# The shared expert's down products in quarters, spread over the search rounds and the gaps of the ranks stage

## What was changed

The 64 down products of the shared expert (32 quarters of a group of 512 tokens, each two chunks of the hidden width) are placed anew. One quarter is done in each of steps 3 to 14, a second one in steps 13 and 14. Two follow step 15, one more follows when the last but one gelu is there, two stand between the counts of the ranks and the matmuls that need `equal_taken`, one stands behind each of the look-ups 0 to 4, and eight behind them all. Groups get banks and hidden tiles of their own. The product on GpSimd for the last group waits until both scans are done (`rank_dve` 6).

```diff
+        KEPT = 3
+        halves_k = [shid[:, k, :, :] for k in range(2)]
+        halves_hid = [hid[:, 0, 2:4, :], hid[:, 1, 0:2, :], hid[:, 1, 2:4, :]]
+        halves_eo = [eo[:, 2 * k:2 * k + 2, :, :].rearrange("p k t d -> p k (t d)") for k in range(2)]
+        shid_of = (halves_k[0], halves_k[1], halves_hid[0], halves_hid[1], halves_hid[2], halves_eo[0], halves_eo[1],
+                   halves_k[0])
+        OUT_BANK = (5, 7, 5, 7, 1, 2, 3, 4)
+        def quarters_of(step):
+            mine = [((step - 3) // 4, (step - 3) % 4)] if 3 <= step < 3 + 4 * KEPT else []
+            return mine + ([(KEPT, step - 13)] if step in (13, 14) else [])
...
-            with pool.Fori(0, NG // 2) as h:
...
+            for g in range(NG):
+                if g == NG - 1:
+                    pool.wait_ge(rank_dve, 6)
+                for c in range(SC):
+                    pool.wait_ge(sh_gelu, SC * g + c + 1)
+                    pool.wait_ge(sh_up, SC * g + c + 1)
+                    nc.gpsimd.tensor_tensor(shid_of[g][:, c, :], sgelu[:, c, :], sup[:, c, :],
+                                            ALU.mult).then_inc(sh_hid, 1)
...
-            def out_half(g, a):
...
+            def out_quarter(g, j):
+                pe.wait_ge(sh_hid, SC * (g + 1))
+                if j == 0 and 2 <= g <= KEPT:
+                    pe.wait_ge(sh_out_copied, g - 1)
+                for c in range(SC):
+                    last = nc.tensor.matmul(bank[OUT_BANK[g]][:, j * D:(j + 1) * D],
+                                            shid_of[g][:, c, j * P:(j + 1) * P], sd[:, c, :],
+                                            start=c == 0, stop=c == SC - 1)
+                if j == 3:
                     last.then_inc(sh_out_done, 1)
...
-                    if g >= 1:
-                        out_half(g - 1, c)
...
+                    for of, j in quarters_of(SC * g + c):
+                        out_quarter(of, j)
...
+            out_quarters(3, 2, 4)
+            pe.wait_ge(sh_gelu, SC * NG - 1)
+            out_quarters(4, 0, 1)
             pe.wait_ge(rank_dve, 6)
+            pe.wait_ge(sh_out_copied, KEPT + 1)
...
+            out_quarters(4, 1, 3)
             pe.wait_ge(rank_dve, 11)
...
-            for n in range(AHEAD + 1):
-                look_up(n)
-            shared(NG)
...
+            look_up(0)
+            out_quarters(4, 3, 4)
+            look_up(1)
+            pe.wait_ge(sh_gelu, SC * NG)
+            out_quarters(5, 0, 1)
+            look_up(2)
+            out_quarters(5, 1, 2)
+            look_up(3)
+            out_quarters(5, 2, 3)
+            look_up(4)
+            out_quarters(5, 3, 4)
+            pe.wait_ge(sh_up, SC * NG)
+            out_quarters(6, 0, 4)
+            out_quarters(7, 0, 4)
+            pe.wait_ge(sh_out_copied, 5)
             turn_tokens(0)
+            pe.wait_ge(sh_out_copied, NG)
...
+            def keep_out(g):
+                act.wait_ge(sh_out_done, g + 1)
+                nc.scalar.activation(hsum[:, 4 * g:4 * g + 4, :],
+                                     bank[OUT_BANK[g]][:, :].rearrange("p (j d) -> p j d", d=D),
+                                     ACT.Copy).then_inc(sh_out_copied, 1)
...
-            shared(NG)
+            for g in range(KEPT + 1, NG):
+                keep_out(g)
             tokens_hi(0)
```

More of the change, by code:

```diff
@@ L851, in _, with out_quarters @@
             pe.wait_ge(consts_ready, 2)
-            def out_half(g, a):
[L855 to L863, removed]
+            def out_quarter(g, j):
[7 more added lines that the diff above has]
+                if j == 3:
                     last.then_inc(sh_out_done, 1)
+            def out_quarters(g, lo, hi):
+                for j in range(lo, hi):
+                    out_quarter(g, j)
             def sum_counts(i):
@@ L878, in shared @@
                         nc.tensor.transpose(bank[0][:, 0:E], least_wide[0:E, :], ident[0:E, 0:E]).then_inc(rank_pe, 1)
[L879 to L888, removed]
-                    if g >= 1:
-                        out_half(g - 1, c)
+                    cols = slice(512 * g, 512 * g + 512)
+                    need(pe, sh_gelu, SC * (g - 1) + c + 1)
+                    nc.tensor.matmul(bank[1 + c][:, :], sg[:, c * P:(c + 1) * P], xT[:, cols],
+                                     start=True, stop=True).then_inc(sh_gate_done, 1)
+                    need(pe, sh_up, SC * (g - 1) + c + 1)
+                    nc.tensor.matmul(bank[3 + c][:, :], su[:, c * P:(c + 1) * P], xT[:, cols],
+                                     start=True, stop=True).then_inc(sh_up_done, 1)
+                    if SC * g + c < DIGITS:
+                        sum_counts(SC * g + c)
+                    for of, j in quarters_of(SC * g + c):
+                        out_quarter(of, j)
             for g in range(NG):
                 shared(g)
+            out_quarters(3, 2, 4)
+            pe.wait_ge(sh_gelu, SC * NG - 1)
+            out_quarters(4, 0, 1)
             pe.wait_ge(rank_dve, 6)
+            pe.wait_ge(sh_out_copied, KEPT + 1)
             for i, a in enumerate((above_sum, equal_sum)):
@@ L1117, in shared @@
             def shared(g):
[L1118 to L1130, removed]
+                for c in range(SC):
+                    if SIGNED <= SC * g + c < DIGITS:
+                        count_signs(SC * g + c)
+                    act.wait_ge(sh_gate_done, SC * g + c + 1)
+                    need(act, sh_hid, SC * (g - 1) + c + 1)
+                    nc.scalar.activation(sgelu[:, c, :], bank[1 + c][:, :], ACT.Gelu).then_inc(sh_gelu, 1)
+                    act.wait_ge(sh_up_done, SC * g + c + 1)
+                    nc.scalar.activation(sup[:, c, :], bank[3 + c][:, :], ACT.Copy).then_inc(sh_up, 1)
+                    for of, j in quarters_of(SC * g + c - 1):
+                        if j == 3:
+                            keep_out(of)
+            def keep_out(g):
[3 more added lines that the diff above has]
+                                     ACT.Copy).then_inc(sh_out_copied, 1)
             for g in range(NG):
                 shared(g)
+            keep_out(KEPT)
             def weights_hi(n):
```

## The computation

```python
scores = jax.nn.softmax(logits, axis=-1).T
topk_weight, topk_idx = jax.lax.top_k(scores, C)      # C = 512 tokens for each of 16 experts
xg = flat_x[topk_idx]
h = jax.nn.gelu(einsum('ecd,eid->eci', xg, Wg)) * einsum('ecd,eid->eci', xg, Wu)
eo = jnp.einsum('eci,edi->ecd', h, Wd) * topk_weight[..., None]
flat_out = jnp.zeros_like(flat_x).at[topk_idx.reshape(-1)].add(eo.reshape(-1, d))
sg = hidden_states @ Sg.T
su = hidden_states @ Su.T
shared = jax.nn.gelu(sg) * su @ Sd.T                  # 128 -> 256 -> 128 for all 4096 tokens
return flat_out + shared
```

## The kernel as it stood

| what | value |
|---|---|
| time, median of 3 runs | 399.22 us (396.76 to 399.54) |
| profiled execution: time, span | 395.4 us, 393.6 us |
| busy share PE, DVE, ACT, POOL | 80%, 64%, 43%, 66% |
| chain that ended last | POOL 32%, PE 31%, issue 15%, DVE 10%, DMA 8% |
| GpSimd's indirect writes L642 x64 | 88.4 us busy, 1381 ns each |
| GpSimd's indirect gathers L622 x64 | 68.7 us busy, 1074 ns each |
| sums of counts L870 of rounds 2 and 14 | start at 118.44 us and 153.88 us |
| last shared product on GpSimd (L610) | at 158.08 us, 1.97 us; the one before took 1.27 us |
| first gather, last indirect write end | 167.38 us, 363.63 us |
| granted clock | 1.00 from 119 to 158 us, 0.50 from 161 to 174 us, 0.99 from 174 to 176 us |

### Profiler output for the unedited kernel

How to read it: one execution, slowest core, us unless ns; L and a number is a source line. 1 busy time by engine, 2 the same in 40 slices (tenths; PEclk the granted TensorE clock), 3 DMA queues, 4 the chain that set the end, 5 groups by cost and what they waited for, 6 DMA issues and landing times.

```text
span 393.6 us, 6466 instructions
## 1 busy us (share of the span) xinstructions
PE 313.7 (80%) x1843; PEld 218.7 (56%) x1843; DVE 252.8 (64%) x755; ACT 167.8 (43%) x416; POOL 261.5 (66%) x321
## 2 busy tenths in 40 slices
PE   3979799996489999368999999869699939961930
PEld 1967588885426666155776677536566616640410
DVE  5843476665686666757666667838577716677493
ACT  2743577675156876215333444323133313310074
POOL 4436688778433443177778787888877878778085
PEclk9998999998579999669999999989879978995995
DMA  8600123322269999133445395946838682566816
GB/s 240 222 28 15 42 70 119 107 97 88 87 102 400 402 403 409 44 106 107 134 130 119 134 323 158 342 99 199 268 52 320 139 292 42 134 192 202 257 32 182
DMA packets 47278, 67.30 MB, mean 171 GB/s; under 512 B 12624, under 2 KB 33104, under 8 KB 47248
## 3 DMA queue, kind: packets, MB, share of 16 engines
q1 hardware_dynamic: 39200, 57.16, 42.6%
q0 software_dynamic: 7680, 8.92, 11.2%
q10 hardware_dynamic: 368, 0.86, 0.7%
HBM read 37.30 MB, written 25.43 MB: 159 GB/s over the span
## 4 chain that ended last, share of the span: by engine, by line
POOL 32%; PE 31%; issue 15%; DVE 10%; DMA 8%; ACT 3%; POOLq 1%; SPq 0%; ACTq 0%; DVEq 0%
POOL ffn_plane L642 15%; POOL xg L622 9%; PE bank L860 4%; PE bank L882 3%; PE bank L885 3%; PE bank L962 3%; DMA xg<-token_table,idx 3%; DMA ffn_plane<-eo,place 2%; PE bank L996 2%; DMA x_sb<-in_x 2%; POOL rstd L596 2%; PE bank L938 1%; PE bank L939 1%; PE bank L940 1%; PE bank L727 1%
## 5 line engine op out<-in xcount | busy, mean ns | idle before, releaser
L642 POOL DMA_INDIRECT ffn_plane<-eo,place x64 | 88.4, 1381 | 20.0 <-issue 18.6
L622 POOL DMA_INDIRECT xg<-token_table,idx x64 | 68.7, 1074 | 26.5 <-issue 17.1
L1150 ACT ACTIVATE gelu<-bank 128x512 f32<-128x512 f32 x64 | 38.2, 597 | 83.9 <-PE bank L940 81.7
L962 PEld LDWEIGHTS bank<-w_down,hid 128*128 128x128 f32 x512 | 59.1, 192 | 6.1 <-issue 4.8
L962 PE MATMUL bank<-w_down,hid 128*128 128x128 f32 x512 | 60.3, 276 | 1.8 <-issue 1.7
L1534 DVE TENSOR_TENSOR hid<-gelu,bank 128x512 f32<-128x512 f32 x64 | 43.9, 686 | 20.7 <-PE bank L940 20.4
L938 PE MATMUL bank<-xgT_hi,w_gu_hi 128*128 128x512 f16 x128 | 50.8, 397 | 1.5 <-DVE xgT_lo L1508 1.5
L939 PE MATMUL bank<-xgT_lo,w_gu_hi 128*128 128x512 f16 x128 | 50.8, 397 | 0.0
L940 PE MATMUL bank<-xgT_hi,w_gu_lo 128*128 128x512 f16 x128 | 50.5, 395 | 0.0
L610 POOL TENSOR_TENSOR early<-early 128x512 f32<-128x512 f32 x16 | 21.0, 1315 | 35.3 <-ACT early L1126 35.3
L1508 DVE TENSOR_TENSOR xgT_lo<-bank,xgT_hi 128x512 f16<-128x512 f32 x16 | 11.1, 692 | 26.0 <-ACT xgT_hi L1145 26.0
(11 more groups left out here) (244 smaller groups left out, 684.0 us busy)
## 6 DMA issues: line engine op xcount, KB each, us to landing
ffn_plane<-hid SPq DMA_DIRECT2D x16, 1024.0 KB, 16.3
w_gu<-in_w_experts SPq DMA_DIRECT2D x16, 512.0 KB, 5.0
xT<-ffn_plane SPq DMA_DIRECT2D x16, 512.0 KB, 6.2
early<-ffn_plane SPq DMA_DIRECT2D x14, 512.0 KB, 6.5
w_down<-in_w_experts SPq DMA_DIRECT2D x16, 256.0 KB, 2.9
x_sb<-in_x SPq DMA_DIRECT2D x8, 256.0 KB, 5.0
xT_now<-xT SPq DMA_DIRECT2D x16, 128.0 KB, 2.0
token_table<-xr SPq DMA_DIRECT2D x16, 128.0 KB, 1.9
```

Source lines behind the costliest of these rows:

```text
L622: nc.gpsimd.indirect_dma_start(out=xg[:, k, t, :], out_offset=None, in_=table[:, :], in_offset=bass.IndirectOffsetOnAxis(ap=idx[:, n, t:t ...
L642: nc.gpsimd.indirect_dma_start(out=planes[plane_of(n)][:, :], out_offset=bass.IndirectOffsetOnAxis(ap=place[:, n, t:t + 1], axis=0), in_=e ...
L962: last = nc.tensor.matmul(made, hid[:, k, c, t * P:(t + 1) * P], w_down[:, k, c * P:(c + 1) * P], start=c == 0, stop=c == IC - 1)
L1150: nc.scalar.activation(gelu[:, c % 2, :], bank[2 + c % 2][:, :], ACT.Gelu, scale=1.0 / W_UP).then_inc(gelu_done, 1)
```

## On the chip

Faster: a run takes 1.3% less time than it did.

The kernel after takes 393.60 us (median of 4 runs, 392.59 to 394.48) against 399.38 us before (median of 4, 396.76 to 401.54). The ratio is 0.9871, with a 95% interval of 0.9826 to 0.9916: about 5.2 us less by the ratio, 5.8 us by the medians. The profiled execution took 393.98 us, its span is 392.2 us. The profiled execution of before (395.4 us) is quick for its kernel, so the two spans show only 1.4 us of this. Every ratio here is formed from fast runs, those within 1.5% of the quickest of their kernel, so where one run is very quick it can leave out half of the others, and the medians, which are of all runs, are the fairer comparison.

What follows compares the result with a forecast made beforehand. TensorE was taken to pace the search, and GpSimd's back-to-back indirect DMAs the stage from the first gather on. Terms 5.7 + 1.2 - 0.3 + 0.4 = 7.0 us, 6.5 taken: 392.7 us, range 389.5 to 396.

Steps and rivals of the forecast that it cites:

- The search saves 5.7 us, as TensorE and VectorE nearly meet: Search rounds: with one quarter TensorE needs some 2.45 us against VectorE's own 2.3 us; 5.7 us saved in all.
- The round behind sum 2: In the search, the round following the sum of counts of round 2: some 0.7 us saved.
- the ten rounds behind it: In the search, rounds 3 to 12: 0.5 us saved in each.
- the last: At the end of the search, rounds 13 and 14: nothing saved.
- The scan without GpSimd's product saves 1.0 us and `above` 0.2 us: Ranks stage: with GpSimd's product behind both scans, the `equal_sum` scan falls from 2.22 to 1.2 us; `above` saves 0.2 us.
- GpSimd's two products then cost VectorE's small steps 0.3 us: Ranks stage: GpSimd's two delayed products fall on VectorE's small steps, losing 0.3 us.
- Part of the ranks stage may run at 2.4 GHz, as TensorE idles less, 0.4 us: Ranks stage: TensorE idles less, so part may run at 2.4 GHz, 0.4 us less.
- The nine quarters behind look-up 4 cost 1 to 4 us against the gathers, and the slack absorbs it: Before the first expert: nine quarters take 4.5 us (8.1 at half clock) against 3.75; its output's 5 us queue wait absorbs the delay.
- The end moves with the first gather: From first gather to last write: GpSimd issues indirect DMAs back to back, 0.30 us between, so an earlier start carries through.
- The way to no gain: First experts: at half clock, nine quarters and four copies push experts 0 to 2 past the slack; 4 to 5 us returned, 397.5 us.

## Afterwards

### Why the prediction was right, and where a step missed

The time, 393.6 us, was forecast as 392.7 us, and the main cause was the one named. **The main cause is the shorter search round.** TensorE set the pace of the search with half a group's down products in each round; with a quarter the twelve rounds from the sum of counts of round 2 to that of round 14 (sum 2 to sum 14) take 29.66 us in place of 35.44 us, which is 5.78 of the 6.35 us by which the first gather comes earlier. Put back by doing each quarter of steps 3 to 12 twice, TensorE's work made that span 33.84 us and the kernel 396.3 us; three times over it made them 38.44 us and 400.2 us. The first of these gives back 4.18 of the 5.78 us; the rest is taken up in the first point below. With nothing of the change in the kernel before but the wait of GpSimd's last two products for the scans, the span stayed at 35.44 us, the first gather at its place (49.08 us after sum 2, 48.94 us before) and the time at 398.7 us (399.3 us before).

Point by point:

- *The search saves 5.7 us, as TensorE and VectorE nearly meet:* right in mechanism, 5.78 us. The round was forecast at 2.45 us and took 2.41. That the two meet was shown by leaving nine of the quarters out: the rounds without one took 2.34 to 2.37 us, with TensorE idle ahead of the sum. The terms were less exact than their total, which was partly luck. A quarter saves 0.99 - 0.55 = 0.44 us of TensorE's work and not 0.50. The round behind sum 2 saved 0.19 us (0.7 forecast), the ten rounds behind it 5.42 us (5.0 forecast), the last 0.17 us (nothing forecast). Where TensorE stood ready and idle VectorE still waited 0.40 us for its sum, where 0.2 to 0.3 us was put in.

  The ten rounds saved more than ten times 0.44 us because of ScalarE, which the prediction left out. In the kernel before the rounds took 2.83 and 3.07 us by turns. In every second one ScalarE waited for the finished half, copied the bank out (L1129), and only then counted; its count ended at 130.13 us, and only then were the weights of the sum loaded (PEld):

```profile
...
128.59 0.60 ACT L1129 ACTIVATE xn<-bank 128x512 f32<-128x512 f32 x1 [0.52 <-PE bank L860]
...
129.31 0.72 ACT L1114 ACTIVATE signs<-by_expert,below 128x512 bf16<-128x512 f32 x1
...
129.94 0.19 ACT L1114 ACTIVATION_READ_ACCUMULATOR signs<-by_expert,below 128x1 f32 x1
...
130.24 0.30 PEld L870 LDWEIGHTS bank<-count,same_expert 128*128 128x128 f32 x2 [0.80 <-DVE hits L1391]
130.27 0.36 PE L870 MATMUL bank<-count,same_expert 128*128 128x7 f32 x2
...
```

  In the rounds between, the weights came in time, beside the up product, and the sum took 0.12 us of the chain in place of 0.35. Six late sums are 1.4 us of the 35.44. In the kernel after a bank is copied once in four rounds, and such a round takes 2.44 us in place of 2.39. With each quarter of steps 3 to 12 done twice TensorE's work there was that of before, but the copies stayed at one in four rounds, and the span was 1.6 us short of 35.44: 0.36 us of this is the round behind sum 2, which holds no down product any more (2.57 us against 2.93), and the other 1.2 us are about what the late sums cost. No run moved the copy alone; that part is read from the traces.
- *The scan without GpSimd's product saves 1.0 us and `above` 0.2 us:* right, 1.37 us for the stretch.
- *GpSimd's two products then cost VectorE's small steps 0.3 us:* this step failed; they cost 1.44 us. I took the products for a light load beside small instructions. The trace shows that an instruction waits for the whole of a product: the two products ran from 154.86 to about 156.1 us and from there to 157.35 us, `wanted_here` took 0.61 us in place of 0.17 and ended at 156.16, and `equal_taken`, 0.69 us alone, was on its row for 1.70 us and ended at 157.89. `equal_before`, which reads one operand from PSUM, took its usual 0.17 us at 155.34 us, inside the first product. With the wait for the scans taken out of the kernel after, the two fell to 0.17 and 0.69 us, the scan went back to 2.22 us, and the matmuls that need `equal_taken` started 8.96 us after sum 14, where with the wait it is 9.06 us; the kernel took 394.6 us (391.3 to 395.3), which its scatter does not tell from 393.6. So the wait, expected to bring 0.9 us, brings nothing. The Trainium skill, page "SBUF — State Buffer", section "Who interferes with whom", says that a VectorE instruction with two SBUF inputs contends with a GpSimd instruction that reads SBUF, and that one with at most one SBUF input, outside the 2-port modes, does not. The rows agree, the held ones being those with both operands in SBUF.
- *Part of the ranks stage may run at 2.4 GHz, as TensorE idles less, 0.4 us:* the gain came, 0.64 us, but the reason given is not shown. The three matmuls of 512 columns came at a granted clock of 1.00 (158 to 159 us) where before they came at 0.50. It is no sure gain: with the quarters done twice, the same matmuls ran at 0.50 again, after the same idle time of TensorE (1.88 us), and with three times at 1.00.
- *The nine quarters behind look-up 4 cost 1 to 4 us against the gathers, and the slack absorbs it:* right, at the low end. They took 4.73 us in the chain (4.5 us forecast at full clock, 8.1 us at half), the granted clock rising to 0.82 over 165 to 168 us. The first expert started 9.80 us after the first gather, 8.78 us before: 1.02 us. GpSimd's first write followed the last gather at 188.38 us with its usual 0.30 us of issue, so it waited for no expert:

```profile
...
187.14 0.94 POOL L632 DMA_INDIRECT xg<-token_table,idx  x1 [0.30 <-issue]
188.38 1.01 POOL L652 DMA_INDIRECT ffn_plane<-eo,place  x1 [0.30 <-issue]
...
```

- *The end moves with the first gather:* right as a tendency, not one for one. Over seven kernels whose first gather lies 41.7 to 51.4 us after sum 2 the medians rise by 0.8 us for each us. GpSimd's 128 indirect DMAs follow each other with 0.30 us of issue between them (the longest gap after the change was 0.61 us), but how long each is held varies, and their stage took 195.6 to 200.2 us in the profiled executions. The lead of the kernel after in its profiled execution was 5.94 us at its first write and still 6.04 us at 282 us, then fell to 2.29 us by the start of the last write, mostly in steps of 0.4 to 1 us on issues that were held. That comparison is with a quick execution of before (395.4 us, where the 19 later runs of that kernel took 396.39 to 402.07 us), so it shows no loss by the change: the medians differ by 5.8 us.

The sum was 7.0 us, of which 6.5 was taken with no reason given; at the first gather 6.35 us were there. The miss of 1.1 us on the contention was made up in part by the scans (0.2) and by the clock (0.2). The way to no gain, experts late enough for GpSimd to wait, did not occur.

What stays open: why the stage behind the first gather is 195.6 us in one profiled execution and 200 us in another. Executions of the kernel before alone lie up to 7 us apart. The held issues depend on where VectorE's long instructions fall against GpSimd's, which was seen but not forecast, and no run changed it by itself.

### What to carry to other kernels

Where two engines hand a small result to and fro and one of them has filler work between, read the other's idle time in a round: it is what thinner filler can bring, and no more. Here 0.87 us of idle time (with about 0.4 us that no filler explains) was worth 0.5 us a round, and taking away the last quarter brought about 0.05 us. Look also at a third engine that empties what the filler fills: a copy ahead of its part of the loop can cost every second round 0.24 us, as ScalarE's did here. Before a GpSimd instruction is moved away from a VectorE instruction, look at what it will stand beside, and count each VectorE instruction there with both operands in SBUF as held to the end of it. A stage whose engine issues back to back carries an earlier start to the end only as well as its own length repeats; compare medians over several kernels, not one pair of traces.

### What the runs showed of the hardware

GpSimd's indirect DMAs are held by VectorE too, and in whole instructions. Timeline of VectorE, then of GpSimd, kernel after: an indirect gather that starts inside a long VectorE instruction with both inputs in SBUF lasts until that instruction's end and about 0.82 us more (175.55 + 0.82 = 176.37 us), in place of 0.94 us in all.

```profile
...
173.27 0.69 DVE L1568 TENSOR_TENSOR hid<-gelu,bank 128x512 f32<-128x512 f32 x1 [1.46 <-PE bank L956]
...
174.34 1.21 DVE L1534 SCALAR_TENSOR_TENSOR w_gu_lo<-w_gu,w_gu_hi 128x1024 f16<-128x1024 f32 x1
...
284.47 1.22 DVE L1520 TENSOR_TENSOR xn<-xn,early 128x1024 f32<-128x1024 f32 x1
...
286.20 1.22 DVE L1534 SCALAR_TENSOR_TENSOR w_gu_lo<-w_gu,w_gu_hi 128x1024 f16<-128x1024 f32 x1
...
```

```profile
...
173.36 0.94 POOL L632 DMA_INDIRECT xg<-token_table,idx  x1 [0.30 <-issue]
174.61 1.76 POOL L632 DMA_INDIRECT xg<-token_table,idx  x1 [0.30 <-issue]
...
284.66 1.84 POOL L632 DMA_INDIRECT xg<-token_table,idx  x1 [0.30 <-issue]
286.81 1.43 POOL L632 DMA_INDIRECT xg<-token_table,idx  x1 [0.30 <-issue]
...
```

In the traces of before and after, the 27 gathers that start under `w_gu_lo` or under an addition of a plane (`xn`) with more than 0.2 us of it to go follow this within 0.1 us. A gather under an instruction with one input in PSUM is not held: the one at 173.36 us, under `hid` of 173.27 us, took 0.94 us. The Trainium skill, page "SBUF — State Buffer", warns in "SBUF: two separate sides" that a VectorE instruction in a 2-port mode keeps GpSimd from writing DMA descriptors, and adds in "Who interferes with whom" that its probe showed no such stall beside a `tensor_tensor`. Here the gather at 284.66 us, under an addition of two fp32 operands in SBUF (L1520), took 1.84 us; for this kernel the measurement decides.

TensorE's granted clock in the ranks stage was no fixed property of the code: the matmuls behind `equal_taken` ran at 1.00, 0.50 and 1.00 with the quarters of the search done once, twice and three times, with the same work from the sum of round 14 on.
